# The odd node unit of each dense trip read with its columns as partitions

**Profiler page.** The page is one execution under the profiler, slowest core; times in us unless marked ns, Lnnn a source line. Parts: engine busy times, 40 slices in busy tenths (PEclk is TensorE's granted clock), DMA queues, the critical chain, the costliest instruction groups (busy, mean ns, idle before and its releaser), DMA issues.

```text
span 1642.5 us, 14332 instructions
## 1 busy us (share of the span) xinstructions
PE 987.2 (60%) x3843; PEld 560.6 (34%) x3843; DVE 1162.9 (71%) x1700; ACT 785.4 (48%) x1116; POOL 1055.9 (64%) x808
## 2 busy tenths in 40 slices
PE   1554443534534334426888878888888688888810
PEld 1454443434434223322333333333333322222200
DVE  5666677877887779759888888888888455555400
ACT  1122232332332323325666666666666588888700
POOL 7788888888888884028787877770000057777777
PEclk9666656556565555557777787777777789999955
DMA  3222233333432333246566666554553323333211
GB/s 82 58 73 63 60 78 70 79 79 68 89 60 58 80 63 83 51 83 141 140 140 153 144 155 147 139 140 121 138 128 97 97 72 82 82 82 82 59 18 18
DMA packets 138828, 150.04 MB, mean 91 GB/s; under 512 B 104275, under 2 KB 106407, under 8 KB 138750
## 3 DMA queue, kind: packets, MB, share of 16 engines
q1 hardware_dynamic: 100350, 123.36, 31.1%
q0 software_dynamic: 38400, 25.78, 8.9%
HBM read 90.93 MB, written 58.00 MB: 91 GB/s over the span
## 4 chain that ended last, share of the span: by engine, by line
POOL 35%; PE 26%; issue 18%; DVE 14%; ACT 4%; DMA 2%; SPq 0%; DVEq 0%; ACTq 0%
POOL keep L584 14%; POOL keep L581 14%; PE psum_all L1457 6%; POOL out_dram L605 6%; PE psum_all L1487 4%; DVE n_sum L1194 3%; DVE x1n L1191 3%; PE psum_all L1467 3%; PE psum_all L1522 3%; PE psum_all L1476 3%; PE psum_all L1542 2%; DVE resn L1224 2%; ACT ends L771 1%; DMA decay<-decay_dram 1%; DVE var L1206 1%
## 5 line engine op out<-in xcount | busy, mean ns | idle before, releaser
L605 POOL DMA_INDIRECT out_dram<-keep,last_idx x200 | 240.5, 1203 | 292.4 <-DVE keep L1311 221.1
L595 POOL DMA_INDIRECT keep<-table,table_i x200 | 300.1, 1501 | 166.4 <-issue 166.4
L584 POOL DMA_INDIRECT keep<-in_x_dram,dst_i x200 | 259.9, 1299 | 61.0 <-issue 61.0
L581 POOL DMA_INDIRECT keep<-in_x_dram,src_i x200 | 254.2, 1271 | 63.5 <-issue 60.7
L1355 PE MATMUL psum_all<-ident,wh 125*65 125x125 f32 x200 | 53.4, 422 | 207.0 <-DVE wh L1048 122.2
L1457 PE MATMUL psum_all<-c1t,wc 96*64 96x500 f32 x400 | 156.7, 800 | 2.6 <-ACT c1t L718 2.6
L1376 PE MATMUL psum_all<-key_diff,side 100*125 100x126 f32 x400 | 115.6, 387 | 69.7 <-ACT side L635 53.6
L1487 PE MATMUL psum_all<-h1t,wc_h 64*96 64x500 f32 x200 | 118.5, 676 | 60.8 <-ACT h1t L710 39.6
L718 ACT ACTIVATE c1t<-psum_all,bc 96x500 f32<-96x500 f32 x200 | 127.0, 668 | 50.0 <-PE psum_all L1487 49.7
L1487 PE MATMUL psum_all<-h1t,wc_bh 64*96 64x500 f32 x200 | 123.8, 703 | 21.1 <-ACT c1t L718 21.0
L1303 DVE TENSOR_TENSOR_SCAN ends<-same,ends,psum_all 64x500 f32<-64x500 f32 x50 | 62.3, 1247 | 85.7 <-ACT psum_all L787 82.7
(11 more groups left out here) (173 smaller groups left out, 2378.0 us busy)
## 6 DMA issues: line engine op xcount, KB each, us to landing
xn<-in_x_dram SPq DMA_DIRECT2D x50, 480.0 KB
out_dram<-resn SPq DMA_DIRECT2D x50, 480.0 KB
src_b<-src_dram SPq DMA_DIRECT2D x25, 390.6 KB
decay<-decay_dram SPq DMA_DIRECT2D x25, 253.9 KB
last_dram<-last_t SPq DMA_DIRECT2D x50, 125.0 KB, 3.3
last_b<-last_dram SPq DMA_DIRECT2D x25, 250.0 KB, 5.5
same_b<-same_dram SPq DMA_DIRECT2D x25, 250.0 KB, 6.4
fill_dram<-fill SPq DMA_DIRECT2D x25, 250.0 KB, 4.7
```

The source lines that it names most:

```text
L581: pool.indirect_dma_start(out=keep[:, t, 0, :], out_offset=None, in_=x, in_offset=bass.IndirectOffsetOnAxis(ap=src_i[:, t:t + 1], axis=0)) ...
L584: pool.indirect_dma_start(out=keep[:, t, 1, :], out_offset=None, in_=x, in_offset=bass.IndirectOffsetOnAxis(ap=dst_i[:, t:t + 1], axis=0)) ...
L595: pool.indirect_dma_start(out=keep[:, t, 0, :], out_offset=None, in_=table, in_offset=bass.IndirectOffsetOnAxis(ap=table_i[:, t:t + 1], ax ...
L605: pool.indirect_dma_start(out=out, out_offset=bass.IndirectOffsetOnAxis(ap=last_idx[:, t:t + 1], axis=0), in_=keep[:, t, 0, :], in_offset= ...
```

**Starting point.**

| | before |
|---|---|
| median of three | 1642.74 us |
| the profiled execution | 1644.3 us |
| its span | 1642.5 us |
| VectorE busy | 1162.9 us (71%) |
| TensorE busy | 987.2 us (60%) |
| GpSimd busy | 1055.9 us (64%) |
| ScalarE busy | 785.4 us (48%) |
| mean granted clock of TensorE | 0.704 of full speed |

**Reference program.**

```python
h = relu(layernorm(x)); x = x + gat(h)            # a node without edges gains tanh(bias)
h = relu(layernorm(x))                            # second layer
c = gelu(concat([h, boxes]) @ W_c1 + b_c1)        # boxes is 0 for a node without edges
x = x + (h + gelu(c @ W_c2 + b_c2))
```

**Change tried.** The even unit of a trip stays as it was. The odd unit is read from a second copy of `x`, laid out on the host with 128 partitions (two nodes' columns) x 1000. ScalarE adds the bias to it per partition. TensorE multiplies it by a centring matrix (identity minus 1/64 within each half), which leaves centred rows in PSUM; ScalarE squares and VectorE normalises them from there. They are then turned as before. The odd unit's last GELU is written in place in PSUM; VectorE adds the turned normalised columns and the turned input to it, TensorE turns the sum back, and ScalarE copies it from PSUM to the buffer that is stored. `h1t` gets two buffers, the odd unit's row buffers go, and the order on each engine is changed as the diff shows. Declarations, the loading of the bias column and its tanh are left out here.

```diff
-            def load(u, s):
+            def load_rows(i):
                 for a, b in ((0, PM), (PM, P)):
-                    sp.dma_start(xn[s][a:b, :, :], nodes(x, u)[a:b]).then_inc(d_xn[s], 16)
+                    sp.dma_start(xn[a:b, :, :], nodes(x, 2 * i)[a:b]).then_inc(d_xn, 16)
+
+            def load_turned(i):
+                sp.dma_start(xt[i % 2][:, :], x_turned[i]).then_inc(d_xt[i % 2], 16)
...
+                if i < PAIRS - 1:
+                    sp.wait_ge(nx1_ok, i + 1)
+                    load_rows(i + 1)
+                if i + 2 < PAIRS:
+                    sp.wait_ge(x1t_ok, i + 1)
+                    load_turned(i + 2)
...
             def squares_nodes(u, s):
-                act.wait_ge(ncen_ok, u + 1)
+                if s == 0:
+                    act.wait_ge(ncen_ok, u // 2 + 1)
+                else:
+                    act.wait_ge(cen_ps, u // 2 + 1)
                 if u >= 1:
                     act.wait_ge(nvar_ok, u)
-                act.activation(n_sq[:, :, :], h1n[s][:, :, :], ACT.Square, scale=D ** -0.5).then_inc(nsq_ok, 1)
+                frm = psum_all[0:P, 0:2, :].rearrange("p b f -> p (b f)") if s else \
+                    h1n[0][:, :, :].rearrange("p j d -> p (j d)")
+                act.activation(n_sq[:, :, :].rearrange("p j d -> p (j d)"), frm, ACT.Square, scale=D ** -0.5)\
+                    .then_inc(nsq_ok, 1)
+
+            def add_bias_turned(i):
+                act.wait_ge(d_xt[i % 2], 16 * (i // 2 + 1))
+                act.wait_ge(c_act, 2)
+                if i >= 2:
+                    act.wait_ge(gt_ok, i - 1)
+                act.activation(x1t[i % 2][:, :, :].rearrange("p k f -> p (k f)"), xt[i % 2][:, :], ACT.Identity,
+                               bias=tanh_col[:, 0:1]).then_inc(x1t_ok, 1)
             def evacuate(u):
                 act.wait_ge(h1t_ps, u + 1)
-                if u >= 1:
-                    act.wait_ge(c1_ps, 4 * u)
-                act.activation(h1t[:, 0, :], psum[0][:, 0:4 * P], ACT.Copy).then_inc(h1t_ok, 1)
-                act.activation(h1t[:, 1, :], psum[1][:, 0:4 * P], ACT.Copy).then_inc(h1t_ok, 1)
+                if u >= 2:
+                    act.wait_ge(c1_ps, 4 * (u - 1))
+                if u % 2 and u >= 3:
+                    act.wait_ge(tsum_ok, u // 2)
+                for k in range(2):
+                    act.activation(h1t[u % 2][:, k, :], psum[k][:, 0:4 * P], ACT.Copy).then_inc(h1t_ok, 1)
             def gelu_hidden(u, quarters):
                 for q in quarters:
...
                                    bias=bc1[:, 0:1]).then_inc(c1_ok, 1)
             def gelu_out(u):
-                if u >= 1:
+                if u >= 1 and u % 2 == 0:
                     act.wait_ge(g2_ps, u)
                 for k in range(2):
                     act.wait_ge(z2_ps, 2 * u + k + 1)
-                    act.activation(g2t[:, k, :], psum[4 + k][:, 0:4 * P], ACT.Gelu, bias=bc2[:, 0:1])\
-                        .then_inc(g2_ok, 1)
-
-            for s in range(2):
-                squares_nodes(s, s)
+                    to = psum[4 + k][:, 0:4 * P] if u % 2 else g2t[:, k, :]
+                    act.activation(to, psum[4 + k][:, 0:4 * P], ACT.Gelu, bias=bc2[:, 0:1]).then_inc(g2_ok, 1)
+
+            def evict_turned(i):
+                act.wait_ge(g2_ps, 2 * i + 2)
+                if i >= 1:
+                    act.wait_ge(d_res[1], 32 * i)
+                act.activation(resn[1][:, :, :].rearrange("p (b j) d -> p b (j d)", b=2), psum_all[0:P, 6:8, :],
+                               ACT.Copy).then_inc(resn_ok, 1)
+
+            add_bias_turned(0)
+            squares_nodes(0, 0)
+            squares_nodes(1, 1)
             for i in range(PAIRS):
                 act.wait_ge(nvar_ok, 2 * i + 2)
                 if i >= 1:
                     act.wait_ge(rstd_ok, i)
                 act.activation(std[:, :, :], var[:, :, :], ACT.Sqrt, bias=ln_eps[:, 0:1]).then_inc(std_ok, 1)
+                more = i < PAIRS - 1
                 if i >= 1:
                     gelu_hidden(2 * i - 1, (3,))
                     gelu_out(2 * i - 1)
+                if more:
+                    add_bias_turned(i + 1)
                 evacuate(2 * i)
-                more = i < PAIRS - 1
                 gelu_hidden(2 * i, (0, 1, 2, 3))
                 if more:
                     squares_nodes(2 * i + 2, 0)
+                if i >= 1:
+                    evict_turned(i - 1)
                 evacuate(2 * i + 1)
                 gelu_out(2 * i)
                 gelu_hidden(2 * i + 1, (0,))
...
                 gelu_hidden(2 * i + 1, (1, 2))
             gelu_hidden(UNITS - 1, (3,))
             gelu_out(UNITS - 1)
+            evict_turned(PAIRS - 1)
...
+            for h in range(2):
+                then(dve.memset(centring[h * D:(h + 1) * D, :], 0.0))
+                then(dve.memset(centring[h * D:(h + 1) * D, h * D:(h + 1) * D], -1.0 / D))
+            dve.wait_ge(ident_ok, 1)
+            then(dve.tensor_tensor(centring[:, :], centring[:, :], ident[:, :], ALU.add))
...
+            def sums_nodes(i):
+                dve.wait_ge(d_xn, 32 * (i + 1))
+                if i >= 1:
+                    dve.wait_ge(s1n_ok, i)
+                dve.tensor_tensor(x1n[:, :, :], xn[:, :, :], bcast(tanh_b[:, :], [P, TN, D], 1), ALU.add)\
+                    .then_inc(nx1_ok, 1)
+                dve.wait_ge(nx1_ok, i + 1)
+                dve.tensor_reduce(n_sum[:, :], x1n[:, :, :], AX.X, ALU.add).then_inc(nsum_ok, 1)
+                if i >= 1:
+                    dve.wait_ge(h1t_ps, 2 * i - 1)
+                dve.wait_ge(nsum_ok, i + 1)
+                dve.scalar_tensor_tensor(out=h1n[0][:, :, :], in0=bcast(n_sum[:, :], [P, TN, D], 2),
+                                         scalar=-1.0 / D, in1=x1n[:, :, :],
                                          op0=ALU.mult, op1=ALU.add).then_inc(ncen_ok, 1)
             def variance_nodes(i, s):
...
                     dve.wait_ge(std_ok, i)
                 dve.tensor_reduce(var[:, s, :], n_sq[:, :, :], AX.X, ALU.add).then_inc(nvar_ok, 1)
-            def add_nodes(i, s):
-                dve.wait_ge(h1n_ok, 2 * i + s + 1)
-                if i >= 1:
-                    dve.wait_ge(resn_ok, 2 * i - 1 + s)
-                dve.tensor_tensor(s1n[s][:, :, :], x1n[s][:, :, :], h1n[s][:, :, :], ALU.add).then_inc(s1n_ok[s], 1)
+            def add_nodes(i):
+                dve.wait_ge(h1n_ok, 2 * i + 1)
+                if i >= 1:
+                    dve.wait_ge(resn_ok, 2 * i - 1)
+                dve.tensor_tensor(s1n[:, :, :], x1n[:, :, :], h1n[0][:, :, :], ALU.add).then_inc(s1n_ok, 1)
             def normalise(i, s):
-                dve.scalar_tensor_tensor(out=h1n[s][:, :, :], in0=h1n[s][:, :, :], scalar=0.0,
+                if s and i >= 1:
+                    dve.wait_ge(h1t_ps, 2 * i)
+                frm = psum_all[0:P, 0:2, :].rearrange("p b (j d) -> p (b j) d", d=D) if s else h1n[0][:, :, :]
+                dve.scalar_tensor_tensor(out=h1n[s][:, :, :], in0=frm, scalar=0.0,
                                          in1=bcast(rstd[:, s, :], [P, TN, D], 2),
                                          op0=ALU.max, op1=ALU.mult).then_inc(h1n_ok, 1)
-            def finish_nodes(i, s):
-                dve.wait_ge(g2_ps, 2 * i + s + 1)
-                dve.wait_ge(s1n_ok[s], i + 1)
-                if i >= 1:
-                    dve.wait_ge(d_res[s], 32 * i)
-                dve.tensor_tensor(resn[s][:, :, :].rearrange("p (b j) d -> p b (j d)", b=2), psum_all[0:P, 6:8, :],
-                                  s1n[s][:, :, :].rearrange("p (b j) d -> p b (j d)", b=2), ALU.add)\
+            def finish_nodes(i):
+                dve.wait_ge(g2_ps, 2 * i + 1)
+                dve.wait_ge(s1n_ok, i + 1)
+                if i >= 1:
+                    dve.wait_ge(d_res[0], 32 * i)
+                dve.tensor_tensor(resn[0][:, :, :].rearrange("p (b j) d -> p b (j d)", b=2), psum_all[0:P, 6:8, :],
+                                  s1n[:, :, :].rearrange("p (b j) d -> p b (j d)", b=2), ALU.add)\
                     .then_inc(resn_ok, 1)
+
+            def residual_turned(i):
+                g = psum_all[:, 4:6, 0:4 * P]
+                dve.wait_ge(g2_ok, 4 * i + 4)
+                dve.tensor_tensor(g, g, h1t[1][:, :, :], ALU.add).then_inc(tsum_ok, 1)
+                dve.wait_ge(tsum_ok, i + 1)
+                dve.wait_ge(g2_ps, 2 * i + 1)
+                dve.tensor_tensor(g2t[:, :, :], g, x1t[i % 2][:, :, :], ALU.add).then_inc(gt_ok, 1)
...
             dve.memset(fill[1][:, 0:1], 0.0).then_inc(zero_ok, 1)
             for i in range(PAIRS):
-                sums_nodes(i, 0)
-                sums_nodes(i, 1)
+                sums_nodes(i)
+                fill_back(i)
                 variance_nodes(i, 0)
+                if i >= 1:
+                    finish_nodes(i - 1)
                 variance_nodes(i, 1)
-                fill_back(i)
-                if i >= 1:
```

(110 more changed lines are left out.)

**Forecast.** The prediction took a loop of latencies through VectorE, ScalarE and TensorE as the bound. Terms summed to 21.8 us per trip, about 22 with waits, against 21.6; 0.4 x 25 = 10 us more plus a little tail gave 1653 us, range 1605 to 1700.

**Effect.** Run time went up by 5.9%.

The changed kernel took 1733.41 us (median of four, 1731.62 to 1734.32), the kernel before 1637.3 us on the same chip (median of four). The ratio is 1.0588, 95% interval 1.052 to 1.0657: slower by 96 us.

The account below looks back on a forecast made before the run.

Parts of the forecast that it names:

- The trip of the kernel before is a loop of latencies and no engine fills it: Dense trips: waits run through VectorE, ScalarE and TensorE in turn; over four trips VectorE is busy 73.2 of 84 us.
- ScalarE gains two copies of about 1.06 us: ScalarE in each dense trip: two added copies of about 1000 columns, near 1.06 us each.
- The path from the last GELU runs through VectorE's six operations, 7.3 us: After the odd unit's last GELU: two residual additions, even residual, next unit's bias, sum and centring, 6 x 1.22 us.
- A trip of about 22 us: One dense trip of the changed kernel: terms sum to 21.8 us, with small semaphore waits about 22, against 21.6 before.
- The last GELU ends 4.7 us after the square root: Start of the trip's sum: odd unit's last GELU ends 4.7 us after the square root's end, as in the kernel before.
- The centring takes 2.4 us on the path: TensorE's eight added centring products per trip: estimated at 2 to 3 us, entered in the trip's sum as 2.4.
- A little at the tail: After the last GELU at the kernel's end: two additions and a copy follow, adding a little time; no size given.

**Why the prediction was wrong.**

The forecast was a time near 1653 us, within 1% of the kernel before or somewhat above, with 1605 to 1700 as its range. The time was 1733.4 us, above the range. The main cause is one wait: ScalarE's copy that adds the bias to the next odd unit needs a buffer that VectorE's second residual addition has just been reading. ScalarE stood still for some 2.6 us before it in 23 of the trips, with the evacuation of the turned even unit behind it. A third buffer for that copy, and nothing else, brought the kernel to 1655.4 us, 15.3 above the kernel before instead of 96.1. So 81 of the 96 us hung on this buffer. The 15.3 us that are left are less than the 41 us that the centring on TensorE costs, below.

- **The trip of the kernel before is a loop of latencies and no engine fills it.** This held: 83 us less busy time on VectorE came with a trip that is 3.5 us longer.
- **ScalarE gains two copies of about 1.06 us.** The size was right (1.13 and 1.02 us). The step that failed is that the bias copy was named as busy time and then had no term in the sum of the trip. The sum let ScalarE go from the last GELU straight to the work that VectorE hands it, and never asked what the copy waits for nor what stands behind it in ScalarE's program. The runs showed a wait of 2.59 us there, and the evacuation behind it began 7.4 us after the trip's square root (the root below); with a third buffer it began 4.7 us after it. The diff answers both: the copy waits for the addition that frees its buffer, and the even unit's evacuation is next.
- **The path from the last GELU runs through VectorE's six operations, 7.3 us.** In the changed kernel it did not decide. The six operations took 7.6 us (1031.47 to 1039.04), but ScalarE could take the square that they feed only 2.3 us later. The chain had left VectorE after the two residual additions, through the bias copy and the evacuation, into 14.6 us of TensorE's hidden layer, turns, output layer, centring and turn back with ScalarE's GELUs between. That path was the longer one because of the wait. With a third buffer for the copy the square waited for VectorE's centring in 13 of 24 trips, and with the copy moved and seven of eight centring products left out in 18, against one in the changed kernel.
- **A trip of about 22 us.** With the third buffer the mean trip is 22.21 us, so the sum is near that of a kernel without the wait. In one trip of that kernel, 21.3 us long, the last GELU ended 3.8 us after the root (forecast 4.7), VectorE's six operations took 7.6 us (7.3) and the rest to the next root 10.0 us (9.8). The agreement of the mean is partly chance, since the next trip took 23.0 us, with TensorE at half the clock in its hidden layer, which the sum does not have. The 21.6 us against which the forecast was set were one trip too; the mean trip of the kernel before was 21.98 us.
- **The last GELU ends 4.7 us after the square root.** It ended 3.8 us after it (1027.69 to 1031.47), while TensorE did its part of the odd unit's output layer at the full clock (granted clock 1.00 from 1029.7 to 1030.8). In the kernel before the granted clock was 0.50 there (1029.1 to 1033.7).
- **The centring takes 2.4 us on the path.** It took 2.01 us as a group; cutting it to one product shortened the trip by 1.72 us, 41 us in 24 trips. It is the second cost, real and on the path: with it nearly gone and the copy moved, the kernel took 1619.0 us, 23.1 less than the kernel before. That is the gain that VectorE's removed operations could have given with the wait out of the way; the centring on TensorE takes it.
- **A little at the tail.** It measured 3.7 us, and 2.6 us more before the first square root.

What stays open: freeing the buffer gave 3.26 us per trip. The evacuation came 2.68 us earlier after the root (7.40 to 4.72). TensorE's busy time for the same products fell by 12.6 us over 24 trips, 0.5 us per trip, with a higher granted clock (below); that is the likely rest, but no run held the clock fixed. Why the kernel with the copy moved stayed 0.47 us per trip behind the one with the third buffer was not tried either.

**What to carry to other kernels.**

When work moves from one engine to another, write down for each new instruction what it waits for and what stands behind it in that engine's program: a waiting instruction costs what it keeps from running, not its own 1.1 us. Look twice at a tile with two buffers that is filled a trip ahead and read last by another engine late in the trip after; here two were not enough, and a third buffer, or the copy placed behind work that was ready, gave back 73 to 81 of 96 us. Busy time taken from an engine whose operations sit in a loop of latencies is a gain only if the loop that is left is shorter. And a run that cuts a term which both explanations contain does not choose between them: here the waits in its timeline did.

**What the runs showed of the hardware.**

TensorE's granted clock changed within most trips. One trip of the changed kernel: busy us of PE, PEld, DVE, ACT and POOL with the number of instructions, then PE's granted clock, DMA share and GB/s:

```profile
1056.70:1060.70 4.00, 0.07 (x3) 0.02 (x2) 3.86 (x4) 1.68 (x3) 3.08 (x4) 0.91 0.66 211
1060.70:1065.80 5.10, 4.25 (x8) 1.16 (x8) 4.96 (x4) 1.94 (x4) 4.49 (x3) 0.50 0.10 19
1065.80:1069.50 3.70, 3.70 (x19) 3.38 (x18) 1.64 (x2) 1.89 (x3) 3.09 (x3) 0.50 0.07 11
```

TensorE did almost nothing for 4 us while ScalarE waited and copied, and then ran at 0.50 (1.2 GHz) for the next 8.8 us of the hidden layer and the turns. That the wait caused the fall is not shown. With seven of eight centring products left out and the same wait of 3.93 us, the first product behind it took 0.66 us, at the full clock (2.4 GHz), in every third trip and 1.14 or 1.15 us in the others. With the third buffer the wait was much shorter, and still the trips alternated between 0.66 and 1.14 us. First the kernel with one centring product, then two trips of the one with the third buffer:

```profile
898.09 0.66 PE L1562 MATMUL psum_all<-h1t,wc_h 64*96 64x500 f32 x1 [3.93 <-ACT h1t L748]
```

```profile
1020.89 1.14 PE L1564 MATMUL psum_all<-h1t,wc_h 64*96 64x500 f32 x1 [0.81 <-ACT h1t L750]
...
1043.93 0.66 PE L1564 MATMUL psum_all<-h1t,wc_h 64*96 64x500 f32 x1 [1.25 <-ACT h1t L750]
```

With the third buffer a trip with the slower first product took 23.0 us and one with the faster 21.3. From the first root to the last, the kernel before, the changed one and the one with the third buffer:

```profile
745.70:1273.10 527.40, 438.35 (x1522) 192.27 (x1524) 456.36 (x383) 340.53 (x502) 283.12 (x188) 0.78 0.58 137
748.30:1359.50 611.20, 459.11 (x1909) 231.28 (x1910) 374.88 (x310) 386.76 (x548) 267.39 (x188) 0.82 0.46 117
748.40:1281.50 533.10, 446.53 (x1909) 226.78 (x1910) 372.54 (x310) 386.31 (x549) 272.43 (x188) 0.84 0.53 134
```

VectorE's additions with both an operand and the result in PSUM took 1.21 us for 1000 columns; those from SBUF to SBUF took 1.22 us for 1024.
